# A four-layer graph network: stores interleaved with loads in the last sweep, part of the second pair sweep's start made ahead, the last scores sent first

**Profiler page.** How to read it: one execution, slowest core, us unless ns; L and a number is a source line. 1 busy time by engine, 2 the same in 40 slices (tenths; PEclk the granted TensorE clock), 3 DMA queues, 4 the chain that set the end, 5 groups by cost and what they waited for, 6 DMA issues and landing times.

```text
span 2594.0 us, 51930 instructions
## 1 busy us (share of the span) xinstructions
PE 2071.9 (80%) x15848; PEld 946.2 (36%) x15848; DVE 2397.0 (92%) x3881; ACT 2239.9 (86%) x2580; POOL 1580.2 (61%) x1450
## 2 busy tenths in 40 slices
PE   3777777687777777777777777768898999999779
PEld 3666666322222222222222222223444444444368
DVE  5999999699999999999999999988898999989767
ACT  2777777599999999999999999978888888888668
POOL 4466665699999999999999999921100111110145
PEclk9999999799999999999999999989999999999979
DMA  3011110244444444444444444479998999999541
GB/s 104 21 31 30 30 30 11 104 179 180 183 183 179 182 178 176 180 178 181 183 179 182 172 181 182 178 273 322 325 333 320 328 332 323 327 322 333 213 131 49
DMA packets 160646, 488.35 MB, mean 188 GB/s; under 512 B 19008, under 2 KB 44672, under 8 KB 160448
## 3 DMA queue, kind: packets, MB, share of 16 engines
q1 hardware_dynamic: 153296, 474.02, 49.2%
q0 software_dynamic: 4688, 12.83, 1.3%
q10 hardware_dynamic: 2592, 0.66, 0.1%
HBM read 252.32 MB, written 235.13 MB: 188 GB/s over the span
## 4 chain that ended last, share of the span: by engine, by line
ACT 35%; issue 21%; PE 16%; DVE 13%; DMA 10%; POOL 2%; ACTq 1%; DVEq 1%; SPq 0%
ACT YG L769 14%; ACT ARENA L758 13%; PE PSUM L1086 5%; PE PSUM L1029 5%; DMA STATS<-skew 4%; DMA skew<-HT 4%; DVE ARENA L1237 3%; ACT YG L758 3%; ACT ARENA L781 2%; DVE YG L1296 2%; DMA MN<-masks 2%; DVE SM L1388 1%; DVE mx L1251 1%; ACT YG L797 1%; ACT SM L820 1%
## 5 line engine op out<-in xcount | busy, mean ns | idle before, releaser
L613 POOL TENSOR_TENSOR ARENA<-HT 128x2048 f32<-128x2048 f32 x256 | 921.7, 3629 | 52.9 <-PE PSUM L1045 52.4
L1045 PE MATMUL PSUM<-ARENA,W1T 128*64 128x512 f32 x3072 | 724.8, 602 | 213.2 <-ACT YG L769 205.3
L758 ACT ACTIVATE ARENA<-ARENA 128x2048 f32<-128x2048 f32 x384 | 887.0, 2584 | 6.4 <-POOL ARENA L613 6.4
L1388 DVE BATCH_NORM_STATS2 SM<-PSUM 128x6 f32<-128x512 f32 x1024 | 645.7, 684 | 15.5 <-PE PSUM L1045 11.1
L769 ACT ACTIVATE YG<-PSUM 128x1024 f32<-128x1024 f32 x320 | 542.3, 1695 | 1.9 <-DMA kept<-YG 1.9
L1045 PEld LDWEIGHTS PSUM<-ARENA,W1T 128*64 128x64 f32 x3072 | 190.7, 136 | 741.4 <-issue 629.0
L1375 DVE TENSOR_TENSOR ARENA<-HT,PSUM 128x2048 f32<-128x2048 f32 x128 | 290.9, 2273 | 0.0
L1045 PE MATMUL PSUM<-YG,W1T 128*64 128x512 f32 x1024 | 245.7, 600 | 53.8 <-ACT YG L769 53.8
L758 ACT ACTIVATE YG<-YG 128x2048 f32<-128x2048 f32 x128 | 281.6, 2592 | 0.0
L635 POOL DMA_DIRECT2D skew<-HT x32 | 17.9, 559 | 428.1 <-ACT HT L829 428.1
L613 POOL TENSOR_TENSOR YG<-HT 128x2048 f32<-128x2048 f32 x64 | 231.8, 3622 | 0.0
(11 more groups left out here) (253 smaller groups left out, 4065.6 us busy)
## 6 DMA issues: line engine op xcount, KB each, us to landing
kept<-YG SPq DMA_DIRECT2D x416, 512.0 KB, 2.6
MN<-kept SPq DMA_DIRECT2D x224, 512.0 KB, 5.7
ARENA<-kept SPq DMA_DIRECT2D x192, 512.0 KB, 6.0
ARENA<-in_adj_dram SPq DMA_DIRECT2D x32, 256.0 KB, 2.8
STATS<-skew POOLq DMA_DIRECT2D x32, 256.0 KB, 6.5
resid<-YG SPq DMA_DIRECT2D x32, 128.0 KB, 1.7
masks<-MN SPq DMA_DIRECT2D x1, 4096.0 KB, 11.2
H<-masks SPq DMA_DIRECT2D x32, 128.0 KB, 4.8
```

Source lines behind the costliest of these rows:

```text
L613: pool.tensor_tensor(pairs(PD[k % RING]), ahead(b, k), here(b, k), ALU.subtract).then_inc(diff_pool, 1)
L758: act.activation(PD[k % RING], PD[k % RING], ACT.Abs).then_inc(abs_a, 1)
L1045: ins = pe.matmul(lane(phase, k)[half * MID:(half + 1) * MID, c * 512:(c + 1) * 512], W1T[:, :], split[:, 2 * c:2 * c + 2, half, :], start ...
L1388: ins = dve.bn_stats(BNS[:, k * 12 + i * 6:k * 12 + i * 6 + 6], lane(phase, k)[:, i * 512:(i + 1) * 512])
```

**Starting point.**

| what | value |
|---|---|
| median of 3 runs | 2604.56 us (2596.31 to 2605.41) |
| the profiled execution's own time | 2595.96 us |
| its span in the profile | 2594.0 us |
| mean granted TensorE clock | 0.978 |
| busy: VectorE, ScalarE, TensorE, GpSimd | 92%, 86%, 80%, 61% |
| HBM traffic over the span | 188 GB/s |
| HBM traffic, second pair sweep | 320 to 333 GB/s by slices |

**Task.**

```python
# x: (32, 256, 128) f32, adj: (32, 256, 256) int32; each layer: h = relu(layernorm(x)); x = x + layer(h, adj)
def layer2(x, A_init, W1, b1, g1, be1, W2, b2, Wg, bg, gg, beg, Wt, bt):   # the pair sweeps
    D = abs(x[:, :, None, :] - x[:, None, :, :])
    h = einsum('bijc,oc->bijo', D, W1) + b1            # 64 channels
    m = mean(h, axis=(0, 1, 2)); v = mean((h - m) ** 2, axis=(0, 1, 2))   # over all batches
    h = leaky((h - m) / sqrt(v + EPS) * g1 + be1)
    s = einsum('bijo,uo->biju', h, W2)[..., 0] + b2[0]
    A = softmax(where(A_init > 0, s, NEG), axis=-1)
    y = einsum('bij,bjc->bic', A, x) @ Wg.T + bg
    mg = mean(y, axis=(0, 1)); vg = mean((y - mg) ** 2, axis=(0, 1))
    y = leaky((y - mg) / sqrt(vg + EPS) * gg + beg)
    return concatenate([x, y], axis=2) @ Wt.T + bt
def layer3(x, adj):                                    # in the last sweep
    scores = x @ x.swapaxes(1, 2) / sqrt(128)
    return softmax(where(adj > 0, scores, -1e12), axis=2) @ x
```

**Patch.** SyncE issues loads for eight pairs of batches ahead and then stores and loads in turn. GpSimd makes the differences of steps 3 and 8 of batch 0 while the first pair sweep ends; ScalarE takes the first magnitude ahead of its last copy of kept products, and TensorE does its matmuls ahead of those of the constants. Memsets and step counts that need no statistics are made before the first pair sweep. After the second pair sweep ScalarE copies the last batch's scores ahead of the exponentials of the batch before.

```diff
@@ -57,6 +57,7 @@
 FULL_AT, TR_AT, YG_AT = 12, 3, 8
 MASK_AT, NORM_AT, TRC_AT, BY_AT = 14, 2, 6, 12
 MASK_LOAD_AT = 12
+PAIRS_AHEAD = 8
 
 
 def wait(eng, sem, count):
@@ -503,16 +504,18 @@
                 wait(sp, mask_back, known(sp, pair * 16))
                 sp.dma_start(MN[:, bass.ds(cols, 2 * T * N)],
                              bass.AP(masks, cols, [[B * T * N, P], [1, 2 * T * N]])).then_inc(mask_back, 16)
-            rows_and_masks(0)
-            with sp.Fori(1, B // 2) as pair:
-                rows_and_masks(pair)
-
             def store(b, s):
                 start, ready = known(sp, b * (N * F)), known(sp, b + 1)
                 sp.wait_ge(fin3, ready)
                 sp.dma_start(bass.AP(out.tensor, start, [[F, P], [P * F, T], [1, F]]),
                              OUT[:, s, :].rearrange("p (t f) -> p t f", t=T)).then_inc(stored[s], 16)
-            with sp.Fori(0, B // 2) as pair:
+            for pair in range(PAIRS_AHEAD):
+                rows_and_masks(pair)
+            with sp.Fori(0, B // 2 - PAIRS_AHEAD) as pair:
+                store(pair * 2, 0)
+                store(pair * 2 + 1, 1)
+                rows_and_masks(pair + PAIRS_AHEAD)
+            with sp.Fori(B // 2 - PAIRS_AHEAD, B // 2) as pair:
                 store(pair * 2, 0)
                 store(pair * 2 + 1, 1)
             for s in range(2):
@@ -619,6 +622,12 @@
                 pool.wait_ge(const_made, n + 6)
                 pool.affine_select(out=fold, in_=fold, compare_op=ALU.not_equal, fill=1.0,
                                    base=off, pattern=[[-1, P]], channel_multiplier=1).then_inc(const_made, 1)
+
+            for q in range(MADE):
+                if MADE_AT[q] < DIFF_LEAD:
+
+                    pool.wait_ge(pair_a, 2 * ((B - 1) * STEPS + STEPS - RING + q + 1))
+                    pool.tensor_tensor(pairs(MD[q]), ahead(0, MADE_AT[q]), here(0, MADE_AT[q]), ALU.subtract).then_inc(diff_b, 1)
 
             def gathered(b):
 
@@ -768,17 +777,19 @@
                     wait_stored(act, b, m)
                     act.activation(OUTGOING[STORE_SLOT[m]], lane(phase, k), ACT.Copy).then_inc(copied_act, 1)
             triples(act, first_pass)
+
+            def magnitude(b, u, q):
+
+                act.wait_ge(diff_b, b * MADE + q + 1)
+                act.activation(MD[q], MD[q], ACT.Abs).then_inc(abs_b, 1)
             for k in range(STEPS - COPY_LAG, STEPS):
+                if k == STEPS - 1:
+                    magnitude(0, 0, 0)
                 take_out(B - 1, (B - 1) % LANES, k)
 
             act.wait_ge(sd_ready, 1)
             act.activation(SCALE1, SCALE1, ACT.Sqrt).then_inc(sd_root, 1)
             act.wait_ge(consts_b, 1)
-
-            def magnitude(b, u, q):
-
-                act.wait_ge(diff_b, b * MADE + q + 1)
-                act.activation(MD[q], MD[q], ACT.Abs).then_inc(abs_b, 1)
 
             def from_made(b, u, q):
 
@@ -827,16 +838,15 @@
                     act.wait_ge(score_b, (b + 1) * STEPS)
                     wait(act, skewed, b * 32 + 16 if not isinstance(b, int) or b > 0 else 0)
                     act.activation(SS[:, :], SCORE[parity], ACT.Identity, bias=C0).then_inc(s_out, 1)
-            for k in range(ABS_LEAD):
-                if k in MADE_AT:
-                    magnitude(0, 0, MADE_AT.index(k))
             for k in range(RECT_LEAD):
                 if k in RECT_ON_ACT:
                     from_kept(0, 0, k)
             couples(act, second_pass)
+            act_tail(B - 1, S_OUT_AT, 1)
             for b in (B - 1, B):
                 for k in range(STEPS):
-                    act_tail(b, k, 1)
+                    if (b, k) != (B - 1, S_OUT_AT):
+                        act_tail(b, k, 1)
             act.wait_ge(sd_ready, 2)
             act.activation(SCALEY, SCALEY, ACT.Sqrt).then_inc(sd_root, 1)
 
@@ -1048,18 +1058,22 @@
             triples(pe, first_pass)
 
 
+            def made_pair(b, u, q):
+
+                pe.wait_ge(abs_b, b * MADE + q + 1)
+                wait(pe, affine_made, b * MADE + q - 1)
+                pair_matmuls(MD[q], PW[(u + q) % 2]).then_inc(pair_b, 1)
+            last = max(k for k in range(STEPS) if (B - 1 + k) % LANES == 0)
+            wait_copied(pe, B - 1, last)
+            pe.wait_ge(stats_a, (B - 1) * STEPS + last + 1)
+            made_pair(0, 0, 0)
+
             pe.wait_ge(vstep, 1)
             pe.wait_ge(const_made, 9)
             pe.matmul(PS[0][:, 0:2], fold, small[:, 0:2], start=True, stop=True).then_inc(pstep, 1)
             pe.wait_ge(vstep, 2)
             pe.matmul(PS[0][:, 2:4], ones[0:MID, :], small[0:MID, 17:19], start=True, stop=True).then_inc(pstep, 1)
             pe.wait_ge(consts_b, 1)
-
-            def made_pair(b, u, q):
-
-                pe.wait_ge(abs_b, b * MADE + q + 1)
-                wait(pe, affine_made, b * MADE + q - 1)
-                pair_matmuls(MD[q], PW[(u + q) % 2]).then_inc(pair_b, 1)
 
             def score_matmuls(b, u, k):
 
@@ -1121,9 +1135,6 @@
                     for i, other in enumerate((U[:, 0, 0:P], U[:, 1, P:N], U[:, 0, P:N], U[:, 1, 0:P])):
                         ins = pe.transpose(PS[0][:, i * P:(i + 1) * P], other, ident[:, :])
                     ins.then_inc(full_b, 1)
-            for k in range(PAIR_LEAD):
-                if k in MADE_AT:
-                    made_pair(0, 0, MADE_AT.index(k))
             couples(pe, second_pass)
             for b in (B - 1, B):
                 for k in range(STEPS):
@@ -1359,6 +1370,15 @@
             for i in range(2):
                 dve.wait_ge(x_saved[i], 16 * (B // 2))
             dve.wait_ge(ht3, B)
+            dve.memset(W2P[:, :], 0.0)
+            dve.memset(WLIN[:, :], 0.0)
+            dve.memset(WREL[:, :], 0.0)
+            chain(dve.memset(U[:, :, :], 0.0))
+            by_step = ident[:, :].rearrange("p (a k) -> p a k", k=SPAN)
+            for i, k in enumerate(MADE_AT + LEAKY_KEPT):
+                chain(dve.tensor_reduce(small[:, 32 + i:33 + i], by_step[:, :, k], AX_X, ALU.add))
+            chain(dve.tensor_reduce(small[:, 28:29], small[:, 32:32 + MADE + len(LEAKY_KEPT)], AX_X, ALU.add))
+            chain(dve.tensor_scalar(small[:, 28:29], small[:, 28:29], -1.0, 1.0, ALU.mult, ALU.add))
 
             def first_pass(b, phase):
                 for k in range(STEPS):
@@ -1448,10 +1468,6 @@
             chain(dve.tensor_scalar(sm[:, 26:27], sm[:, 22:23], 1 - LEAK, None, ALU.mult))
             chain(dve.scalar_tensor_tensor(sm[:, 26:27], sm[:, 26:27], -1.0, sm[:, 26:27], ALU.mult, ALU.max))
             chain(dve.tensor_tensor(sm[:, 26:27], sm[:, 26:27], W2C, ALU.mult))
-            dve.memset(W2P[:, :], 0.0)
-            dve.memset(WLIN[:, :], 0.0)
-            dve.memset(WREL[:, :], 0.0)
-            chain(dve.memset(U[:, :, :], 0.0))
             for half in range(2):
                 rows = slice(half * MID, (half + 1) * MID)
                 at = SPAN - 1 + half * SPAN
@@ -1459,11 +1475,6 @@
                 dve.tensor_copy(WLIN[rows, at:at + 1], sm[rows, 25:26])
                 chain(dve.tensor_copy(WREL[rows, at:at + 1], sm[rows, 26:27]))
 
-            by_step = ident[:, :].rearrange("p (a k) -> p a k", k=SPAN)
-            for i, k in enumerate(MADE_AT + LEAKY_KEPT):
-                chain(dve.tensor_reduce(sm[:, 32 + i:33 + i], by_step[:, :, k], AX_X, ALU.add))
-            chain(dve.tensor_reduce(sm[:, 28:29], sm[:, 32:32 + MADE + len(LEAKY_KEPT)], AX_X, ALU.add))
-            chain(dve.tensor_scalar(sm[:, 28:29], sm[:, 28:29], -1.0, 1.0, ALU.mult, ALU.add))
             dve.wait_ge(pstep, 2)
             chain(dve.tensor_tensor(sm[:, 29:30], PS[0][:, 2:3], sm[:, 28:29], ALU.mult))
             chain(dve.tensor_tensor(C0, sm[:, 29:30], B2C, ALU.add))
@@ -1536,9 +1547,7 @@
                     dve.wait_ge(own_b, b + 1)
                     dve.tensor_reduce(mx[:, 0, 0:T], SM[:, 0, :].rearrange("p (t j) -> p t j", t=T), AX_X, ALU.max,
                                       negate=True).then_inc(max_b, 1)
-            for k in range(DIFF_LEAD):
-                if k in MADE_AT:
-                    made_differences(0, 0, MADE_AT.index(k))
+            dve.wait_ge(diff_b, len([k for k in MADE_AT if k < DIFF_LEAD]))
             for k in range(RECT_LEAD):
                 if k in RECT_ON_DVE:
                     rectified(0, 0, k)
```

**After the run.** The edit saved 0.7% of the run time.

| | before | after |
|---|---|---|
| median of 6 runs | 2603.27 us | 2583.66 us (2579.03 to 2591.02) |
| ratio after / before | | 0.993, 95% interval 0.991 to 0.9949 |
| profiled execution's own time | 2595.96 us | 2581.77 us |
| span in the profile | 2594.0 us | 2579.8 us |

The medians lie 19.6 us apart, the two profiled executions 14.2 us. Of the 5.4 us between these two figures, 3.9 us stand ahead of everything the change touches: in the profiled execution after, GpSimd's first difference of the first pair sweep begins at 499.49 us, in the one before at 495.63. The front sweep ahead of it has the same instructions in both, and of all executions profiled for this study the one of before had the shortest. From the first difference to the last copy of a kept block both take 1221.09 us.

A forecast was written before the change was run, and what follows sets the result against it. VectorE alone was taken to hold the seam, and the second sweep to run with DMA engines at least 90% busy. 4.7 + 2.2 + 8.6 = 15.5 us off 2604.56 gave 2589, drawn to 2588; range 2577 to 2598.

The forecast's parts named there:

- the seam: Between the two pair sweeps: first scores about 9.4 us earlier, of which half, 4.7 us, was counted as kept.
- the last sweep: No store issued before the last load of 16 pairs landed; issuing eight pairs ahead should remove 8.6 us.
- the last scores: End of the second pair sweep: ScalarE copied complete scores behind exponentials; sending them first saves 2.2 us.
- loads chained behind stores: In the last sweep, waits of about 3 us at each of eight pairs, seam gain lost: near 2618 us; slower 0.03.

The follow-up runs named there:

- the constants' part: Kernel before with only the memsets, five reductions, their sum and the negation moved ahead of the first pair sweep: 2596.69 us in one run, against 2601.82.

**Why the prediction was right, and which step of it was mis-sized.**

The main cause of the shorter time is two serial waits that fell away, one at the seam between the pair sweeps and one in the last sweep, with a smaller one between them. The three parts were put into the kernel before one at a time. The seam's part alone (differences, first magnitude and first matmuls made ahead of the constants, memsets and reductions ahead of the first pair sweep) took it from 2601.95 to 2592.95 us (9.0 us), the stores interleaved with loads alone to 2594.75 us (7.2 us), and the last scores sent first brought their copy 1.4 us forward. Together 17.6 us, against 19.6 us for the whole (2603.27 to 2583.66 us), within its interval of 13 to 23 us. The prediction was 2588 us, with 15.5 us by its sum. It came near in part because its errors have opposite signs: the seam was put too low, the two other terms too high.

**The last sweep, forecast 8.6 us, measured 7.2 in the medians.** The forecast said that outputs waited in a full pair of buffers because no store was issued before the last load, and that loads only eight pairs ahead would end this. The mechanism was as forecast. In the kernel before, SyncE issued loads of 16 pairs of batches in program order, each behind the landing of the one before, and only then a first store at 2506.37 us, while outputs 1 and 2 had filled both buffers by 2498.8. VectorE idled 7.40 us, TensorE's first matmuls behind the wait took 0.85 us for four where 0.45 us is usual (granted clock 0.52 from 2509 to 2515 us), and three maxima took 17.89 us in place of 9.30. The forecast took its 8.6 us from this one trace, which has the longest stall of the five with the old order; in the four others it cost 5.3 to 7.4 us. It also called the matmuls at 2515.38 us score matmuls: they are the product of weights and rows in the same step, whose maximum stands at 2515.42 us, so the 8.6 us come out the same. With eight pairs ahead the first store is issued at 2489.86 us and the sweep steps on at 3.07 us. With the stores alone the three maxima took 9.30 us and the kernel 7.2 us less. The fear that loads chained behind stores would come late did not come true: the ninth pair was issued at 2493.62 us, and from 2475 to 2575 us no engine of the trace after waits for rows or masks. Its one wait for a transfer is for stores:

```profile
DVE ARENA L1583 <- DMA out_dram<-ARENA: 0.8, 2, 0.6
```

**The last scores, forecast 2.2 us, measured 1.4.** ScalarE had them waiting behind exponentials, as forecast; but in the changed kernel their last matmul ends just at the copy's new start, 15.3 us after the scores of the batch ahead. The forecast put them complete at 2449.4 us in the trace before; their last matmuls there end at 2450.1 us, and the difference is the 0.8 us that are missing.

**The seam, forecast 4.7 us, measured 6.6 to 6.9 in the traces and 9.0 in the medians.** This is the step that missed. Two things were said: the first score matmul would come 9.4 us earlier, and half of that would be lost, because the second sweep already moved 320 to 333 GB/s with the DMA engines about 90% busy, and its loads would begin when they did. The first held: counted from the start of the last copy of a kept block, the first score matmul came at 19.20 us before and at 9.87 after. The second failed: it took a rate that a balanced sweep happened to need for the ceiling of the transfers. That the loads begin at the same point was right: 3.9 us after the start of the last kept copy in both kernels. The transfer view of the kernel after, from 1730 to 1790 us (busy share and rate in 40 slices), shows what they do when work is waiting:

```profile
DMA  9999999999999999999999999999999999972897
GB/s 311 350 377 407 415 421 415 426 407 410 399 415 407 412 410 407 412 412 388 418 397 398 411 418 396 393 407 404 410 421 399 418 394 399 408 298 95 251 377 246
```

The kernel before shows it too, in the same stretch of its own trace:

```profile
GB/s 325 385 434 407 410 426 407 429 399 213 385 276 358 363 396 298 401 399 251 290 275 298 309 396 423 421 412 374 396 412 399 134 298 19 259 171 335 322 355 134
```

From 1860 to 2430 us the changed kernel has:

```profile
DMA packets 54848, 186.33 MB, mean 327 GB/s; under 512 B 6899, under 2 KB 10195, under 8 KB 54844
```

and the kernel before:

```profile
DMA packets 54953, 187.01 MB, mean 328 GB/s; under 512 B 6908, under 2 KB 10108, under 8 KB 54950
```

The loads that the earlier start left behind ran at about 410 GB/s and had caught up by about 1783 us; from 1790 to 2430 us no engine's list of waits names a kept block. The Trainium skill, page "HBM Reference", section "Specifications (TRN2)", states about 425 GB/s for a core that streams alone; the slices at 400 to 426 GB/s agree with it. Single slices of 1.5 us in the trace before reach 434. And the sweep was not bound by its bytes: with half of every kept block left out it moved 177 GB/s and its length from batch 0's to batch 30's scores fell only from 673.51 to 663.76 us. The same stretch averages 677.5 us in four kernels without the work ahead and 677.8 us in three with it, so no loss on the way shows; and one of 2 us would have left the kernel with the seam's part alone outside the interval that its medians gave.

What was lost lay within the first batch instead: 9.3 us at the first score matmul were 6.6 us when its scores were copied. With the memsets and reductions left in the serial run the first score matmul came 2.2 us later (12.07 us) and the batch's scores at the same time (35.97 us against 35.86 to 36.08). Two things stand there, both of nearly the same length. The first are the loads: the first of them is issued only when the first sweep's stores have landed, VectorE waits 3.33 us for a kept block in the changed kernel, and from 1740 to 1750 us it is busy throughout (10.00 of 10 us). The second is TensorE, whose first 56 score matmuls ran at the lower clock. The chain that ended last in the changed kernel goes through them (start us, length us, what):

```profile
1730.45 5.87 PE PSUM L1100 x56
1736.32 1.87 PE PSUM L1039 x8
1738.19 2.77 PE PSUM L1100 x48
```

and so it does with half of every kept block left out:

```profile
1728.49 6.09 PE PSUM L1100 x56
```

The windows from 1732 to 1740 us, first of the changed kernel, then of the one with the seam's part alone (the third figure from the end is the granted clock):

```profile
1732.00:1740.00 8.00, 8.00 (x88) 3.69 (x84) 3.85 (x5) 5.61 (x5) 0.00 (x0) 0.76 1.02 399
1732.00:1740.00 8.00, 7.37 (x104) 3.58 (x100) 3.84 (x4) 6.27 (x5) 0.00 (x0) 0.96 1.01 396
```

With half blocks VectorE's wait shrinks to 0.6 us, TensorE's 56 matmuls stay slow, and the scores come at 35.22 us, 0.9 us earlier. With the seam's part alone TensorE was at the full clock sooner, VectorE still waited 3.2 us for a block, and the scores came at 35.86 us, 0.2 us earlier. So neither alone explains the loss of 2.7 us; no run took both away, and the rest stays open. Of the seam's parts the work made ahead carries the gain: alone it gave 6.75 us at the first scores, and the constants' part, worth 2.0 us by itself, adds nothing on top.

That the seam gave 9.0 us in the medians where its trace shows 6.9 is within the interval of the ratio (0.9947 to 0.9975, or 6.5 to 13.8 us). The forecast of 4.7 us lies outside it.

**What to carry to other kernels.**

A rate seen in a balanced sweep can be what the sweep asks for and not what the transfers can do; look for a stretch with a backlog, or halve the bytes, before counting a gain as lost to them. Stores and loads in one program order need the loads' lead cut to what the pipeline consumes, or the first store waits for the last load. When two parts of a change shorten the same serial run, measure them together: the second may only move the wait to what the run was hiding, here the first loads.

**What was not expected of the hardware.**

With half of the load bytes the median time of the score transfers from issue to landing fell from 4.9 to 2.0 us, but only every other batch became shorter, by 0.7 us.

In the runs profiled the second sweep repeats to a few hundredths of a microsecond in some batches (21.34 us) and takes 22.9 us in others of the same kind, at different places in each run: 673.5 to 680.5 us for 30 batches. A term of 2 us can't be read from that stretch of a single trace; the distances at the seam, which repeat within 0.3 us, can carry it.

TensorE ran the first score matmuls of the changed kernel at 1.08 to 1.11 us for eight where 0.61 us is usual, after its idle time of 3.56 us at the seam. The granted clock was 0.50 from 1730 to 1735 us; 1 is 2.4 GHz and one half the lower level of 1.2 GHz. With the seam's part alone, after an idle time of 3.55 us at the same place, the same stretch had 0.74, and eight matmuls took 0.62 us from 1733.03 us on, 3.0 us after the first. The matmuls in front are the same in both, so how long this slow stretch lasts differs between two executions whose instructions at this place are the same.
